# Layer 2 attention with its products taken batch by batch on a zero-padded copy of x

## The chip, the cores and the metric

The kernel runs on one core of one Trainium2 chip. The metric is the device time of one execution in microseconds, given as the median of several runs; the profile below is one execution more. Five engines work side by side and meet at semaphores: TensorE (PE in the rows, its weight loads PEld), VectorE (DVE), ScalarE (ACT), GpSimd (POOL) and SyncE (SP).

## What is computed

Four gated cross-attention blocks and four gated feed-forward blocks follow one another on `x` of 16 batches x 128 tokens x 128 features. The change is in the third attention (`L2_xattn`, an mLSTM cell with 4 heads of 32 features). Queries are the normalised x, keys and values are the context. Cut to what matters:

```python
if_in = concatenate([q, k, v], axis=-1)
ig = if_in @ igate_w + igate_b ; fg = if_in @ fgate_w + fgate_b      # one value per token and head
cs = cumsum(log_sigmoid(fg), axis=2)
log_D = where(ltr, cs - swapaxes(cs_shift), -inf) + swapaxes(ig)
max_log_D = max(log_D, axis=-1)
D = exp(log_D - max_log_D)                                            # the decays, 128 x 128 per batch and head
qk = einsum('bhsd,bhtd->bhst', qh, kh / sqrt(32))                     # the products, 128 x 128 per batch and head
C = qk * D
h = einsum('bhst,bhtd->bhsd', C / (max(abs(sum(C)), exp(-max_log_D)) + EPS), vh)
x = x + tanh(g) * layernorm_per_head(h) * (1 + out_w)
```

## The kernel before, in words

The 16 batches are worked on in four groups of four (`GB` = 4 batches, `NG` = 4 groups, index `i`). Every layer has one program per engine, and each engine runs its program in the order in which it is written; nothing reorders work. The layer here is `L2A`, after the feed-forward layer `L1F` and before `L2F`. The work of L2A's group 0, and the first steps of group 1, are written into the last turns of L1F's programs; the rest stands in `l2a_pe`, `l2a_dve`, `l2a_act` and `l2a_pool`.

For a group, with x normalised by VectorE (`norm_apply_dve`, L265) and turned by TensorE and ScalarE (L309, L315) into `m_xT[i % 2]` (features on the partitions, 4 x 128 tokens along the columns), the steps are:

- gates: `l2a_gates_pe` (L1655), then logarithms on ScalarE (L1440 to L1442), running sums `l2a_sums_pe` (L1661, L1662), a transposition `l2a_rows_pe` (L1666), the running maximum and its split in three bf16 parts on VectorE (`l2a_max_dve`, L1525 to L1531), and `l2a_back_pe` (L1670).
- decays: `l2a_decays_pe(i, h)` fills one PSUM bank with the exponents of one head for all four batches (a mask product L1679 and four bf16 products L1681), and ScalarE's `l2a_decay_act` (L1457) takes four exponentials of 128x128 from it, with a bias for each batch and head.
- products: `l2a_products_pe(i, pair)` (L1692) makes the products of two heads for four batches: eight matmuls, each on the 32 partitions of one head, with 128 columns, the two heads in turn and in two banks (`QK` = banks 3 and 5). The two heads of a pair lie on different partitions.
- `l2a_scaled_dve` (L1544) multiplies one bank of products (128x512) with the exponentials; the result is `m_c`.
- values: `l2a_values_pe` (L1702) multiplies `m_c` with the values, 33 columns to a matmul, 4 matmuls a call.
- then `l2a_weighed_dve` (L1555 to L1562), mean and variance, `l2a_out_dve` (L1577, L1579), the update of x (L321), the statistics of the group after next (L257), a power on GpSimd (`norm_pool`, L295) and the normalisation L265.

TensorE's order in a turn of `l2a_pe` is: products pair 0, decays 0 and 1, the turn of the next group's x, decays 2, values 0, gates of the next group, decays 3, values 1, products pair 1, sums of the next group, values 2, rows, values 3, back. Below, (2,1) is group 2, pair 1 of the products.

A float32 matmul stands in the trace as two records, a bf16 one and a float32 transposition as one.

GpSimd has little to do here: after L1F's weights (L2463 to L2465) it makes one power per group. `l2a_pool` is a loop of those. `k_rot` is a buffer of 128 x 2048 that layer 1's attention filled and used, and which lies idle from then on.

Of the kernel before, what the change touches and what calls it, by code (L numbers as in the profile page):

```python
# [30 lines left out]
GB = 4  # L31
# [97 lines left out]
def build(nc, x_in, ctx_in, ctxT_in, cell_in, seq_in, imask_in, pack_in, out, layers=LAYERS):  # L129
    with ExitStack() as stack:  # L130
# [44 lines left out]
        w_inv = sb("w_inv", [128, 3 * FF0 // BLOCK])  # L175
        k_rot = sb("k_rot", [128, B * D])
        kr_t = sb("kr_t", [128, GB, D])
        kr_r = sb("kr_r", [128, GB, D])
# [122 lines left out]
        def turned(l):  # L301

            return 4 * (l if l < L1A else l - 1)
# [818 lines left out]
        def l1f_pool(pool, ended):  # L1122
            norm_pool(pool, L1F, 0)
            norm_pool(pool, L1F, 1)
            pool.wait_ge(ln_rstd, normed(L1F) + 2)
            bias_pieces(pool, ended, W("l3_b2"), g_b2[:, :], b_left[:, :], b_mid[:, :]).then_inc(l3f_bias, 1)
            pool.wait_ge(l3f_bias, 1)
            ended.straight_over()
            for i in range(NG):
                if i + 2 <= NG and l1f_normed(i + 2):  # L1130
                    norm_pool(pool, *l1f_norm_of(i + 2))
                if i == 1:
                    l3f_weights_pool(pool, ended)
            if L2A < layers:
                norm_pool(pool, L2A, 1)

        def l1f_taps_dve(dve, ended, i):
# [140 lines left out]
        def l1f_pe(pe):  # L1278
# [65 lines left out]
            for i in range(NG + 2):  # L1344
# [69 lines left out]
        m_zero = work(S, p=NB)  # L1414
        m_xT = (xnT, work(GB, S))
        m_v = [work(NB, DH32 + 1) for _ in range(2)]
        m_d, m_c = work(2, GB, S), work(H4, T)
        m_den, m_abs, m_h, m_sq = work(NB), work(NB), work(NB, DH32), work(NB, DH32)
# [5 lines left out]
            l2a_nM, l2a_MT_psum, l2a_end_in, l2a_end, l2a_bias_psum, l2a_qk_psum, l2a_d, l2a_c, l2a_var, \  # L1424
            l2a_rstd = (
                sem(f"l2a_{n}") for n in "const v gates_psum g log lf cs_psum a aT_psum M nM MT_psum end_in end "
                "bias_psum qk_psum d c var rstd".split())

# [22 lines left out]

        def l2a_decay_act(act, i, h):
            act.wait_ge(l2a_bias_psum, i * H4 + h + 1)
            if i * H4 + h >= 2:
                act.wait_ge(l2a_c, i * H4 + h - 1)
            for b in range(GB):
                last = act.activation(m_d[:, h % 2, b, :], by4(DB[h % 2])[:, b, :], ACT.Exp,  # L1457
                                      bias=m_a[:, i % 2, b * H4 + h:b * H4 + h + 1])
            last.then_inc(l2a_d, 1)
# [79 lines left out]

        def l2a_scaled_dve(dve, i, h):  # L1540

            dve.wait_ge(l2a_qk_psum, i * H4 + h + 1)
            dve.wait_ge(l2a_d, i * H4 + h + 1)
            dve.scalar_tensor_tensor(m_c[:, h, :], bank[QK[h % 2]][:, :], DH32 ** -0.5,  # L1544
                                     m_d[:, h % 2, :, :].rearrange("p b s -> p (b s)"), ALU.mult, ALU.mult)\
               .then_inc(l2a_c, 1)
# [124 lines left out]

        def l2a_decays_pe(pe, i, h):

            if h == 0:
                pe.wait_ge(l2a_nM, i + 1)
            if i * H4 + h >= 2:
                pe.wait_ge(l2a_d, i * H4 + h - 1)
            out = by4(DB[h % 2])
            pe.matmul(out, identb[:, :], m_future.unsqueeze(1).to_broadcast([128, GB, S]), start=True, stop=False)  # L1679
            for b in range(GB):  # L1680
                mm = pe.matmul(out[:, b, :], onehot[:, b * H4 + h, :], m_nM[:, i % 2, :], start=False, stop=(b == GB - 1))  # L1681
            mm.then_inc(l2a_bias_psum, 1)

        def l2a_products_pe(pe, i, pair):

            if i or pair:
                pe.wait_ge(l2a_c, i * H4 + 2 * pair)
            for b in range(GB):
# [7 lines left out]
        def l2a_values_pe(pe, i, h):  # L1696
            if h == 0:
                pe.wait_ge(l2a_v, i + 1)
            pe.wait_ge(l2a_c, i * H4 + h + 1)
            for b in range(GB):  # L1700
                at = (b % 2 * H4 + h) * (DH32 + 1)
                mm = pe.matmul(bank[HV[b // 2]][:, at:at + DH32 + 1], m_c[:, h, b * S:(b + 1) * S],  # L1702
                               m_v[i % 2][:, b * H4 + h, :], start=True, stop=True)
            if h == H4 - 1:
                mm.then_inc(y_ready, 1)
# [748 lines left out]
        def l3f_weights_pool(pool, ended):  # L2454
# [11 lines left out]
            ended.straight_over()  # L2466

        def l2a_pool(pool, ended):
# [244 lines left out]
```

## Time and profile before

| | |
|---|---|
| Median of 3 runs | 740.2 us (739.33 to 741.13) |
| The profiled execution | 745.74 us, its span 744.0 us |
| Mean granted TensorE clock | 0.876 |
| TensorE busy, matmuls | 612.7 us, 82% of the span |
| VectorE / ScalarE / GpSimd busy | 510.9 / 365.5 / 164.1 us |

Times in rows are microseconds from the span's start. A busy share tells how long an engine had something in hand, not that it set the pace; the granted clock is the share of TensorE's full speed, where 1.00 is 2.4 GHz and 0.50 is 1.2 GHz. The chain that ended last is followed back from the last instruction, at each step to what released it. "issue" there is time in which the engine waited for nothing that the profile shows. Matmul durations overlap, since one begins before the one ahead has drained, so prices of matmuls are taken from the start of one group to the start of the next. In the timeline, the brackets at the end of a row hold the engine's idle time before it, and what ended it.

### The profile page before, as it was taken

How to read it: one execution, taken by the hardware profiler on the slowest of the kernel's cores; microseconds unless marked ns; L12 is line 12 of the kernel's file. 1: busy time of each engine (PE TensorE's matmuls, PEld its weight loads, DVE VectorE, ACT ScalarE, POOL GpSimd, SP SyncE). 2: the span in 40 equal slices, each digit the busy share in tenths (PEclk: the TensorE clock that was granted, in tenths of full speed). 3: DMA queues.
4: the chain of work that ended last, by engine and by line, in shares of the span. 5: the costliest groups of instructions: out<-in, count | busy, mean ns of one | idle time of the engine just before them, and what ended most of it. 6: DMA issues, size and time to landing. Idle time of an engine off the chain costs nothing.

```text
span 744.0 us, 11670 instructions
## 1 busy us (share of the span) xinstructions
PE 612.7 (82%) x4326; PEld 416.4 (56%) x4326; DVE 510.9 (69%) x1163; ACT 365.5 (49%) x855; POOL 164.1 (22%) x171
## 2 busy tenths in 40 slices
PE   4654940499997998989987879999889999999786
PEld 2543410196674665657876445656575666665465
DVE  5787798879986766655656866766645686686253
ACT  4421578380015564555233255655556777767111
POOL 3116100079851016000000022223250011000010
PEclk9865885689998999986555899999999999999799
DMA  9500000000000000000000000000000000000000
GB/s 318 255 0 0 1 0 0 0 1 1 1 1 0 1 0 1 1 1 1 0 1 1 0 0 1 2 1 1 1 1 1 2 2 1 3 2 2 1 28 30
DMA packets 3511, 12.42 MB, mean 17 GB/s; under 512 B 512, under 2 KB 640, under 8 KB 3328
## 3 DMA queue, kind: packets, MB, share of 16 engines
q1 hardware_dynamic: 3456, 11.69, 4.1%
q8 instruction: 34, 0.56, 0.3%
q14 instruction: 21, 0.17, 0.1%
HBM read 10.64 MB, written 1.05 MB: 16 GB/s over the span
## 4 chain that ended last, share of the span: by engine, by line
PE 43%; issue 27%; DVE 23%; ACT 5%; POOL 2%; DVEq 0%; POOLq 0%
PE bank L2000 3%; PE bank L782 3%; PE bank L2357 2%; PE bank L2092 2%; PE bank L2048 2%; PE bank L979 2%; PE bank L2063 2%; PE bank L2081 2%; PE bank L2366 2%; PE bank L801 2%; PE bank L1311 2%; PE bank L1296 2%; PE bank L2002 2%; DVE area L934 1%; PE bank L309 1%
## 5 line engine op out<-in xcount | busy, mean ns | idle before, releaser
L295 POOL TENSOR_TENSOR rstd<-var,minus_half 128x4 f32<-128x4 f32 x28 | 29.5, 1053 | 311.3 <-DVE var L248 311.3
L2243 ACT ACTIVATE area<-bank,area 128x128 f32<-128x128 f32 x256 | 73.1, 398 | 19.3 <-DVE area L2278 19.3
L1986 POOL TENSOR_TENSOR area<-area 128x512 f32<-128x512 f32 x32 | 32.6, 1042 | 81.8 <-DVE area L1909 81.8
L2278 DVE TENSOR_REDUCE area<-bank 128x4 f32<-128x512 f32 x64 | 41.1, 685 | 12.1 <-PE bank L2357 12.0
L1828 ACT ACTIVATE area<-bank,area 128x128 f32<-128x128 f32 x128 | 36.3, 377 | 25.2 <-DVE area L1918 25.2
L882 POOL TENSOR_TENSOR area<-ctx,k_rot 128x512 f32<-128x512 f32 x32 | 40.9, 1315 | 0.0
L2000 PE MATMUL bank<-xnT,pack 128*128 128x512 f32 x64 | 36.4, 669 | 5.1 <-DVE area L1884 2.6
L795 PE MATMUL bank<-onesb,identb 128*128 128x512 bf16 x30 | 8.8, 466 | 34.3 <-ACT area L642 34.3
L979 PEld LDWEIGHTS bank<-area,pack 128*128 128x128 f32 x256 | 30.5, 192 | 11.1 <-DVE area L934 7.7
L2366 PE MATMUL bank<-pack,area 128*128 128x128 f32 x256 | 35.2, 278 | 1.5 <-ACT area L2243 1.1
L2357 PE MATMUL bank<-area 32*128 32x512 f32 x128 | 36.1, 640 | 0.0
L1296 PE MATMUL bank<-pack,area 128*128 128x512 f32 x64 | 34.6, 622 | 0.0
L2366 PEld LDWEIGHTS bank<-pack,area 128*128 128x128 f32 x256 | 28.0, 141 | 11.6 <-issue 6.9
L2284 DVE COPY area<-bank 128x512 f32<-128x512 f32 x32 | 22.0, 689 | 17.9 <-PE bank L2366 14.9
L1311 PEld LDWEIGHTS bank<-pack,area 128*128 128x128 f32 x256 | 30.8, 192 | 6.3 <-issue 6.3
L979 PE MATMUL bank<-area,pack 128*128 128x128 f32 x256 | 31.6, 277 | 3.0 <-DVE area L934 3.0
L1189 DVE TENSOR_TENSOR area<-area 128x512 f32<-128x512 f32 x32 | 22.0, 702 | 16.8 <-ACT area L1044 13.4
L1799 ACT ACTIVATE area<-bank 128x512 f32<-128x512 f32 x28 | 16.2, 600 | 32.3 <-PE bank L2000 23.5
L1884 DVE COPY area<-bank 128x512 f32<-128x512 f32 x20 | 13.7, 690 | 26.4 <-PE bank L2000 18.4
L1044 ACT ACTIVATE area<-bank 128x512 f32<-128x512 f32 x32 | 18.5, 596 | 26.8 <-PE bank L1296 26.7
L1311 PE MATMUL bank<-pack,area 128*128 128x128 f32 x256 | 31.1, 275 | 0.0
L972 PE MATMUL bank<-area,pack 128*128 128x512 f32 x64 | 29.9, 595 | 0.9 <-DVE area L934 0.9
(348 smaller groups left out, 1515.9 us busy)
## 6 DMA issues: line engine op xcount, KB each, us to landing
pack<-in_pack SPq DMA_DIRECT2D x1, 4309.5 KB, 19.8
out<-x_all SPq DMA_DIRECT2D x4, 256.0 KB, 2.2
pack<-in_pack SPq DMA_DIRECT2D x1, 576.0 KB, 10.0
x_all<-in_x SPq DMA_DIRECT2D x2, 256.0 KB, 4.0
area<-in_cell SPq DMA_DIRECT2D x2, 256.0 KB, 4.7
area<-in_seq SPq DMA_DIRECT2D x2, 256.0 KB, 5.4
ctxT<-in_ctxT SPq DMA_DIRECT2D x2, 256.0 KB, 5.4
ctx<-in_ctx SPq DMA_DIRECT2D x2, 256.0 KB, 5.8
```

The lines of the kernel that those rows point to most:

```text
L882: pool.tensor_tensor(r_kv[:, n, :].rearrange("p (d h e) -> p d h e", d=DH8, h=8), l1a_half(v, n, False), l1a_half(k, n, True), ALU.mult).t ...
L972: pe.matmul(bank[l1a_bank(t)][:, :], W("causalT"), r_kv[:, n, :], start=True, stop=True).then_inc(l1a_sum_psum, 1)
L979: last = pe.matmul(bank[6 + i % 2][:, b * D:(b + 1) * D], W("ident"), r_m[:, b % 2, :, d * 64:(d + 1) * 64], start=(d == 0), stop=(d == DH ...
L1296: pe.matmul(bank[3 + n % 3][:, :], l1f_x1_of(i)[:, b, :], W("l1_expertT", half * 512, 512), start=False, stop=True)\
L1311: mm = pe.matmul(by4(2)[:, b, :], e_ys[:, n % 4, at:at + D], W("ident"), start=(e == 0), stop=(e == E1 - 1))
L1828: last = act.activation(t_p[:, m % 6, c, :], by4(4 + m % 4)[:, c, :], ACT.Exp, bias=t_nmax[:, m % 4, c:c + 1])
L1986: pool.tensor_tensor(t_p[:, m % 6, :, :], t_p[:, m % 6, :, :], bc(t_g[:, u % 2, half * C2:(half + 1) * C2], C2, -S), ALU.mult).then_inc(l2 ...
L2000: last = pe.matmul(out, w, xnT[:, :, :], start=True, stop=True)
L2243: last = act.activation(c_p[:, m % 4, g, :], by4(4 + m % 4)[:, g, :], ACT.Exp, bias=c_nmax[:, m % 4, g:g + 1])
L2278: dve.tensor_reduce(c_nmax[:, m % 4, :], by4(4 + m % 4), AX_X, ALU.max, negate=True).then_inc(l3a_max, 1)
L2357: pe.matmul(by4(4 + m % 4), c_qT[rows, i % 2, b * S:(b + 1) * S], c_kpad[i % 2][rows, :, b * S:(b + 1) * S], start=False, stop=True).then_ ...
L2366: last = pe.transpose(by4(2 + m % 2)[:, g, :], c_p[:, m % 4, g, :], W("ident"))
```

## The change

The loops over heads and over batches change places. One matmul per batch now makes the products of all four heads: 128 rows against 512 columns. So that heads don't mix, its moving operand is `m_xpad`, 128 x 4 x 512, which for head h holds x on that head's 32 partitions and zeros elsewhere. There are two such buffers, `k_rot` and a new one, `m_padded`. GpSimd clears both once and then fills them, one group each, by four copies of 32x512 (`l2a_padded_pool`), which wait for the turned x, and from group 2 on for the products that read the buffer last. Products wait for the copy. Decays, exponentials, scaling and values go by batches as well, with the same number and shapes of instructions on ScalarE and VectorE.

```diff
+        m_padded = sb("m_padded", [128, 4, T])
...
             if L2A < layers:
+                for k in range(2):
+                    last = pool.memset(m_xpad[k], 0.0)
+                ended(last)
+                ended.straight_over()
+                l2a_padded_pool(pool, 0)
                 norm_pool(pool, L2A, 1)
+                l2a_padded_pool(pool, 1)
...
+        m_xpad = (k_rot[:, :].rearrange("p (h t) -> p h t", h=H4), m_padded[:, :, :])
...
-        def l2a_decay_act(act, i, h):
...
-            for b in range(GB):
-                last = act.activation(m_d[:, h % 2, b, :], by4(DB[h % 2])[:, b, :], ACT.Exp,
+        def l2a_decay_act(act, i, b):
...
+            for h in range(H4):
+                last = act.activation(m_d[:, b % 2, h, :], by4(DB[b % 2])[:, h, :], ACT.Exp,
                                       bias=m_a[:, i % 2, b * H4 + h:b * H4 + h + 1])
...
         def l2a_products_pe(pe, i, pair):
 
-            if i or pair:
-                pe.wait_ge(l2a_c, i * H4 + 2 * pair)
-            for b in range(GB):
-                for h in (2 * pair, 2 * pair + 1):
-                    rows = slice(h * DH32, (h + 1) * DH32)
-                    at = (i * GB + b) * S
-                    mm = pe.matmul(by4(QK[h % 2])[:, b, :], ctxT[rows, at:at + S], m_xT[i % 2][rows, b, :], start=True, stop=True)
-                    if b == GB - 1:
-                        mm.then_inc(l2a_qk_psum, 1)
+            pe.wait_ge(l2a_padded, i + 1)
+            for b in (2 * pair, 2 * pair + 1):
+                if i or pair:
+                    pe.wait_ge(l2a_c, i * GB + b - 1)
+                at = (i * GB + b) * S
+                pe.matmul(by4(QK[b % 2]), ctxT[:, at:at + S], m_xpad[i % 2][:, :, b * S:(b + 1) * S],
+                          start=True, stop=True).then_inc(l2a_qk_psum, 1)
...
+        def l2a_padded_pool(pool, i):
+            pool.wait_ge(xnT_ready, turned(L2A) + i + 1)
+            if i >= 2:
+                pool.wait_ge(l2a_qk_psum, (i - 1) * GB)
+            for h in range(H4):
+                rows = slice(h * DH32, (h + 1) * DH32)
+                last = pool.tensor_scalar(m_xpad[i % 2][rows, h, :], m_xT[i % 2][rows].rearrange("p b s -> p (b s)"),
+                                          1.0, 0.0, ALU.mult, ALU.add)
+            last.then_inc(l2a_padded, 1)
+            pool.wait_ge(l2a_padded, i + 1)
+
         def l2a_pool(pool, ended):
-            with pool.Fori(2, NG) as i:
+            for i in range(2, NG):
                 norm_pool(pool, L2A, i)
+                l2a_padded_pool(pool, i)
```

TensorE before, in the turn of group 2, from the second call of values to back; L1702 is values, L1692 the products of pair 1, L1661 and L1662 the sums, L1666 rows:

```order
L1702 MATMUL bank<-area 128x33 [waits l2a_c]
L1702 MATMUL bank<-area 128x33 x3
L1692 MATMUL bank<-xnT,ctxT 128x128 [waits l2a_c]
L1692 MATMUL bank<-xnT,ctxT 128x128 x7
L1661 MATMUL bank<-area,pack 128x16 [waits l2a_lf]
L1662 MATMUL bank<-area,pack 128x16
L1702 MATMUL bank<-area 128x33 [waits l2a_c]
L1702 MATMUL bank<-area 128x33 x3
L1666 MATMUL bank<-pack,area 16x128 [waits l2a_a]
```

The same place now (values are L1708, the products L1699, sums L1669 and L1670, rows L1674):

```order
L1708 MATMUL bank<-area 128x33 [waits l2a_c]
L1708 MATMUL bank<-area 128x33 x3
L1699 MATMUL bank<-k_rot,ctxT 128x512 [waits l2a_c,l2a_padded]
L1699 MATMUL bank<-k_rot,ctxT 128x512 [waits l2a_c]
L1669 MATMUL bank<-area,pack 128x16 [waits l2a_lf]
L1670 MATMUL bank<-area,pack 128x16
L1708 MATMUL bank<-area 128x33 [waits l2a_c]
L1708 MATMUL bank<-area 128x33 x3
L1674 MATMUL bank<-pack,area 16x128 [waits l2a_a]
```

The place in the queue is the same; eight matmuls of 128 columns have become two of 512, with a wait for the copy.

GpSimd before, at the end of L1F's program and the start of L2A's (L2464 and L2465 round L3F's weights, L295 is the power of a normalisation):

```order
L2464 TENSOR_SCALAR pack<-pack 128x512 [waits pool_ended]
L2465 TENSOR_SCALAR pack<-pack 128x512 [waits pool_ended]
L295 TENSOR_TENSOR rstd<-var,minus_half 128x4 [waits ln_var] x2
L2469 UNCONDITIONAL_BRANCH
L2469 ISA
L295 TENSOR_TENSOR rstd<-var,minus_half 128x4 [waits ln_var]
```

And now (L296 is the power, L1137 the clearing, L2480 the copies):

```order
L2471 TENSOR_SCALAR pack<-pack 128x512 [waits pool_ended]
L296 TENSOR_TENSOR rstd<-var,minus_half 128x4 [waits ln_var]
L1137 MEMSET k_rot 128x2048
L1137 MEMSET m_padded 128x2048
L2480 TENSOR_SCALAR k_rot<-xnT 32x512 [waits xnT_ready,pool_ended]
L2480 TENSOR_SCALAR k_rot<-xnT 32x512 x3
L296 TENSOR_TENSOR rstd<-var,minus_half 128x4 [waits ln_var,l2a_padded]
L2480 TENSOR_SCALAR m_padded<-area 32x512 [waits xnT_ready]
L2480 TENSOR_SCALAR m_padded<-area 32x512 x3
L296 TENSOR_TENSOR rstd<-var,minus_half 128x4 [waits ln_var,l2a_padded]
```

The powers of groups 1, 2 and 3 of L2A, and the first of L2F, now each stand behind the copies of a group.

## Rows read from the trace of the kernel before

**Rows 1.** The page: busy time of each engine, and TensorE's granted clock by slices.

```profile
PE 612.7 (82%) x4326; PEld 416.4 (56%) x4326; DVE 510.9 (69%) x1163; ACT 365.5 (49%) x855; POOL 164.1 (22%) x171
...
PEclk9865885689998999986555899999999999999799
```

**Rows 2.** Busy time by stretches: start:end, length, busy of each engine, granted clock.

```profile
337.20:344.00 6.80, 6.66 (x66) 6.01 (x66) 2.56 (x5) 5.41 (x15) 0.00 (x0) 1.00 0.00 0
344.00:412.00 68.00, 59.03 (x324) 52.22 (x324) 43.99 (x138) 19.32 (x69) 3.02 (x3) 0.50 0.00 1
412.00:415.70 3.70, 3.70 (x6) 1.63 (x7) 2.33 (x14) 0.60 (x1) 1.01 (x1) 0.50 0.00 0
```

**Rows 3.** The chain that ended last, groups 2 and 3: start, length, what.

```profile
377.59 1.89 PE bank L1702 x8
...
383.66 2.01 PE bank L1692 x16
385.67 0.54 PE bank L1661 x2
...
388.37 0.23 PE bank L1666
...
388.62 0.42 DVE area L1525
...
398.89 0.70 DVE area L1544
...
405.80 2.06 PE bank L1692 x16
...
408.44 0.68 DVE area L1544
```

**Rows 4.** Timeline of TensorE, products and wide matmuls at either clock: start, length.

```profile
316.92 1.02 PE L1296 MATMUL bank<-pack,area 128*128 128x512 f32 x2
317.78 1.95 PE L1311 MATMUL bank<-pack,area 128*128 128x128 f32 x16
...
340.74 1.16 PE L1692 MATMUL bank<-xnT,ctxT 32*128 32x128 f32 x16
341.83 1.97 PE L1702 MATMUL bank<-area 128*128 128x33 f32 x16
...
412.02 4.21 PE L2000 MATMUL bank<-xnT,pack 128*128 128x512 f32 x5
...
415.57 4.52 PE L2000 MATMUL bank<-xnT,pack 128*128 128x512 f32 x10
```

**Rows 5.** Timeline of TensorE, idle time behind the products of pair 0.

```profile
319.66 1.16 PE L1692 MATMUL bank<-xnT,ctxT 32*128 32x128 f32 x16
321.99 1.04 PE L1327 MATMUL bank<-area,pack 128*32 128x512 f32 x2 [1.17 <-DVE area L1202]
...
352.66 1.11 PE L309 MATMUL bank<-pack,xn 128*128 128x128 f32 x4 [0.60 <-DVE xn L265]
...
355.45 1.89 PE L1702 MATMUL bank<-area 128*128 128x33 f32 x8 [0.82 <-DVE area L1544]
...
396.93 1.12 PE L309 MATMUL bank<-pack,xn 128*128 128x128 f32 x4 [2.56 <-DVE xn L265]
```

**Rows 6.** Timeline of VectorE, what waits for products and for rows.

```profile
346.30 0.41 DVE L1525 TENSOR_TENSOR_SCAN area<-area,bank 16x128 f32<-16x128 f32 x1 [1.18 <-PE bank L1666]
...
407.83 1.29 DVE L1544 SCALAR_TENSOR_TENSOR area<-bank,area 128x512 f32<-128x512 f32 x2 [4.68 <-PE bank L1692]
```

**Rows 7.** Timeline of ScalarE, x of group 0 turned.

```profile
313.73 0.59 ACT L315 ACTIVATE xnT<-bank 128x512 f32<-128x512 f32 x1
```

**Rows 8.** Groups of GpSimd's instructions over the span: busy, mean ns of one.

```profile
L2217 POOL TENSOR_SCALAR area<-area,pack 128x512 f32<-128x512 f32 x16 | 10.8, 696 | 52.8 <-ACT area L2230 52.8
L2464 POOL TENSOR_SCALAR pack<-pack 128x512 f32<-128x512 f32 x2 | 4.2, 2096 | 0.2
...
L2558 POOL MEMSET onehot<- 96x2048 bf16 x1 | 1.8, 1802 | 0.0
```

More of the change, by code:

```diff
@@ L1415, in build @@
         m_xT = (xnT, work(GB, S))
+        m_xpad = (k_rot[:, :].rearrange("p (h t) -> p h t", h=H4), m_padded[:, :, :])
         m_v = [work(NB, DH32 + 1) for _ in range(2)]
-        m_d, m_c = work(2, GB, S), work(H4, T)
+        m_d, m_c = work(2, H4, S), work(GB, H4 * S)
         m_den, m_abs, m_h, m_sq = work(NB), work(NB), work(NB, DH32), work(NB, DH32)
@@ L1424, in build @@
             l2a_nM, l2a_MT_psum, l2a_end_in, l2a_end, l2a_bias_psum, l2a_qk_psum, l2a_d, l2a_c, l2a_var, \
-            l2a_rstd = (
+            l2a_rstd, l2a_padded = (
                 sem(f"l2a_{n}") for n in "const v gates_psum g log lf cs_psum a aT_psum M nM MT_psum end_in end "
-                "bias_psum qk_psum d c var rstd".split())
+                "bias_psum qk_psum d c var rstd padded".split())
         GATES, UPTO, BEFORE, AT, MT = 0, 2 * NB, 3 * NB, 4 * NB, 4 * NB + S
@@ L1450, in l2a_end_act @@
             act.activation(m_end[:, i % 2, :], m_end[:, i % 2, :], ACT.Exp, scale=-1.0).then_inc(l2a_end, 1)
-        def l2a_decay_act(act, i, h):
-            act.wait_ge(l2a_bias_psum, i * H4 + h + 1)
-            if i * H4 + h >= 2:
-                act.wait_ge(l2a_c, i * H4 + h - 1)
-            for b in range(GB):
-                last = act.activation(m_d[:, h % 2, b, :], by4(DB[h % 2])[:, b, :], ACT.Exp,
+        def l2a_decay_act(act, i, b):
+            act.wait_ge(l2a_bias_psum, i * GB + b + 1)
+            if i * GB + b >= 2:
+                act.wait_ge(l2a_c, i * GB + b - 1)
+            for h in range(H4):
+                last = act.activation(m_d[:, b % 2, h, :], by4(DB[b % 2])[:, h, :], ACT.Exp,
                                       bias=m_a[:, i % 2, b * H4 + h:b * H4 + h + 1])
@@ L1538, in l2a_end_dve, with l2a_scaled_dve @@
                .then_inc(l2a_end_in, 1)
[L1540 to L1545, printed above, removed]
+        def l2a_scaled_dve(dve, i, b):
+            dve.wait_ge(l2a_qk_psum, i * GB + b + 1)
+            dve.wait_ge(l2a_d, i * GB + b + 1)
+            dve.scalar_tensor_tensor(m_c[:, b, :], bank[QK[b % 2]][:, :], DH32 ** -0.5,
+                                     m_d[:, b % 2, :, :].rearrange("p h s -> p (h s)"), ALU.mult, ALU.mult)\
                .then_inc(l2a_c, 1)
@@ L1670, in l2a_back_pe, with l2a_decays_pe @@
             pe.matmul(bank[R][:, MT:MT + NB], m_M, W("ident")[0:NB, 0:NB], start=True, stop=True).then_inc(l2a_MT_psum, 1)
-        def l2a_decays_pe(pe, i, h):
-            if h == 0:
+        def l2a_decays_pe(pe, i, b):
+            if b == 0:
                 pe.wait_ge(l2a_nM, i + 1)
[L1676 to L1679, printed above, removed]
-            for b in range(GB):
-                mm = pe.matmul(out[:, b, :], onehot[:, b * H4 + h, :], m_nM[:, i % 2, :], start=False, stop=(b == GB - 1))
+            if i * GB + b >= 2:
+                pe.wait_ge(l2a_d, i * GB + b - 1)
+            out = by4(DB[b % 2])
+            pe.matmul(out, identb[:, :], m_future.unsqueeze(1).to_broadcast([128, H4, S]), start=True, stop=False)
+            for h in range(H4):
+                mm = pe.matmul(out[:, h, :], onehot[:, b * H4 + h, :], m_nM[:, i % 2, :], start=False, stop=(h == H4 - 1))
@@ L1682, in l2a_decays_pe @@
             mm.then_inc(l2a_bias_psum, 1)
         def l2a_products_pe(pe, i, pair):
-            if i or pair:
-                pe.wait_ge(l2a_c, i * H4 + 2 * pair)
-            for b in range(GB):
-                for h in (2 * pair, 2 * pair + 1):
-                    rows = slice(h * DH32, (h + 1) * DH32)
-                    at = (i * GB + b) * S
-                    mm = pe.matmul(by4(QK[h % 2])[:, b, :], ctxT[rows, at:at + S], m_xT[i % 2][rows, b, :], start=True, stop=True)
-                    if b == GB - 1:
-                        mm.then_inc(l2a_qk_psum, 1)
@@ L1696, in l2a_values_pe @@
-        def l2a_values_pe(pe, i, h):
-            if h == 0:
+            pe.wait_ge(l2a_padded, i + 1)
[5 more added lines that the diff above has]
+                          start=True, stop=True).then_inc(l2a_qk_psum, 1)
+        def l2a_values_pe(pe, i, b):
+            if b == 0:
@@ L1698, in l2a_values_pe @@
                 pe.wait_ge(l2a_v, i + 1)
-            pe.wait_ge(l2a_c, i * H4 + h + 1)
-            for b in range(GB):
+            pe.wait_ge(l2a_c, i * GB + b + 1)
+            for h in range(H4):
                 at = (b % 2 * H4 + h) * (DH32 + 1)
-                mm = pe.matmul(bank[HV[b // 2]][:, at:at + DH32 + 1], m_c[:, h, b * S:(b + 1) * S],
+                mm = pe.matmul(bank[HV[b // 2]][:, at:at + DH32 + 1], m_c[:, b, h * S:(h + 1) * S],
                                m_v[i % 2][:, b * H4 + h, :], start=True, stop=True)
-            if h == H4 - 1:
+            if b == GB - 1:
@@ L2466, in l3f_weights_pool @@
             ended.straight_over()
+        def l2a_padded_pool(pool, i):
+            pool.wait_ge(xnT_ready, turned(L2A) + i + 1)
+            if i >= 2:
+                pool.wait_ge(l2a_qk_psum, (i - 1) * GB)
+            for h in range(H4):
+                rows = slice(h * DH32, (h + 1) * DH32)
[3 more added lines that the diff above has]
+            pool.wait_ge(l2a_padded, i + 1)
         def l2a_pool(pool, ended):
-            with pool.Fori(2, NG) as i:
+            for i in range(2, NG):
                 norm_pool(pool, L2A, i)
+                l2a_padded_pool(pool, i)
         def l3f_act(act, ended):
```

## The prediction

> **What bounds the kernel now.** First the page: TensorE is busy 82% of the span, no other engine over 70%, and the granted clock has one long low piece, slices 19 to 22 of 40 [rows 1]. By stretches, that piece is this layer: 1.00 up to 344.0, then 0.50 for 68 us, until 415.7 [rows 2]. So TensorE works at 1.2 GHz where the change is made, and all its prices here are needed at both levels.
>
> Then the chain. Take group 2. From 377.59 (values 0) to 388.60 (end of rows) every piece is TensorE's: 11.0 us, in which products (2,1) are 2.01. From 388.62 (the running maximum, L1525) to the next first scaling (398.89 to 399.59) it is VectorE with one power of GpSimd: 11.0 us [rows 3]. The two alternate, which gives the turn of 22.1 us (383.66 to 405.80). What lengthens TensorE's piece lengthens the turn; what TensorE does meanwhile beside VectorE's piece does not.
>
> **The change part by part.** *Products.* Full clock first: the old pair (0,1) takes from 340.74 to 341.83, that is 1.09 us; one wide float32 matmul takes from 316.92 to 317.78, 0.86 us, and two 1.72 [rows 4]. So a pair grows by 0.63. Half clock: the old pair takes from 383.66 to 385.67, 2.01 us [rows 3]. Two wide ones take twice 1.72, 3.44; L2000's first four records, two matmuls, go from 412.02 to 415.57, 3.55, the upper bound [rows 4]. A pair grows by 1.43 (at most 1.54). The instructions are fewer (16 records to 4), but the columns that pass are as many, and 16 narrow records taking 1.09 instead of 1.72 can only mean that two heads' matmuls passed side by side, which the wide form gives up.
>
> The Trainium skill (TensorE: Matmul & The Clock Gate, Part 3) has this as a rule, and it speaks against the change: a matmul on 32 rows takes as long as one on 128, and the gain of small ones comes from different row groups running at once. Were that overlap complete for two heads, the old pair would be 0.86 and 1.72, and the growth 0.86 and 1.72 instead of 0.63 and 1.43; the rows show less, and the sum goes by the rows.
>
> Now where each pair stands.
> - (0,0), at 319.66, is followed by 1.17 us in which TensorE waits for VectorE [rows 5]. Growth 0.63, hidden: 0. Without that cover it would be 0.63.
> - (1,0), (2,0), (3,0) grow by 1.43 and are followed by decays 0 and 1, then by the wait for the normalised x: 2.56 us before 396.93 for group 3 and the same for group 2 (the pattern repeats), 0.60 before 352.66 for group 1, with another 0.82 before values 0 at 355.45 [rows 5]. Together 1.42 against 1.43. Hidden: 0 for all three. The exponentials come later by as much, but VectorE reaches them only after four normalisations and the weighing.
> - (0,1), at 340.74, full clock, growth 0.63, and TensorE goes on without a gap to rows, for which VectorE waits 1.18 us until 346.30 [rows 6]. On the path. Against it stands that the clock fell at 344.0 in that run, shortly after these products. If it falls there again, the 0.63 us pushed past 344.0 run at half clock: +1.26. If the fuller matmuls keep it up for a while, the 2.3 us from 344.0 to 346.3 take half: +0.63 - 1.1 = -0.5. Between the two I take 0.1, nearer to the second, since the stretch from 337.2 to 344.0 kept 1.00 to its end [rows 2] and now gets more columns in its last part.
> - (1,1) and (2,1), half clock, wholly in TensorE's piece of the turn: +1.43 each, +2.86. Their first bank is ready after 1.72 instead of 2.01, but values 2 stand behind sums in TensorE's queue, and nothing on the path starts earlier.
> - (3,1): no sums follow. VectorE waits 4.68 us for it and does both scalings from 407.83, the second from 408.44 [rows 3, 6]. Now the second can't start before 405.80 + 3.44 + 0.15 = 409.4: +0.95. What follows on VectorE (L2A's last update, then L2F's first ones) is a chain that it sets alone, so this stays.
>
> *The clock.* After this layer it rose at 415.7, as soon as two of L2000, wide and on all rows, had gone by [rows 2, 4]. The new products are the same shape, twice per turn. When it rises as (i,1) ends, sums, values 2 and rows, 385.67 to 388.60, go at full clock: 2.93 us become about 1.47. That this work does scale shows in values: 16 records are busy for 1.97 us at full clock [rows 4], 8 records for 1.89 at half [rows 3]. So a refund is 1.47, just the price of the pair. It falls again soon, since values and gates keep the array hardly filled, as in the 68 us at 0.50, so the first half of TensorE's piece sees nothing of it. The clock's changes aren't tied to the program, so a refund may come early, late or not at all: I count one for two pairs, -1.47. Bounds: none, and both plus half a microsecond each.
>
> *GpSimd.* Two clearings of 2048 columns: 1.80 us for as many bf16 elements, at most double for float32 [rows 8], in a stretch where GpSimd makes nothing but a power before x of group 0 is turned, at 314.32 [rows 7]. Cost 0. A copy: the same form, multiply and add on 512 columns, is 0.70 us (L2217); the dearest two-step one is 2.10 (L2464) [rows 8]. I take 0.70, the same operations: four are 2.8, ready at 317.2, before TensorE asks at 319.66 [rows 5]. At 2.10 they would end at 322.7 (rival C). For the other groups x is turned 10 us and more before its products. The powers queued behind the copies are asked for after these: group 3's at 372.5 behind copies done by about 358. Cost 0.
>
> *Decays, exponentials, scalings, values*: other indices, same counts, shapes and places. Cost 0.
>
> **Sum**: 0.1 + 2.86 + 0.95 - 1.47 = 2.4 us. The profiled execution took 745.74 us, 5.5 above the median; it would be 748.1. Put on the median of 740.2 it is 742.6.
>
> **Rivals.**
> - A, *the clock more than pays* (faster). In its favour: the layer is slow only because of the clock. It decides if the rise comes while the new products still run, in groups 1 and 2, and the clock lasts to the next group's values 0. Then each pair ends 0.5 earlier (+1.43 - 1.47 - 0.5), values 0 and gates save 1.7 in one of the two following turns, (0,1) gives -0.5, (3,1) +0.5: 2 x (-0.54) - 1.7 - 0.5 + 0.5 = -2.8, 737.4. If it held the whole of TensorE's pieces, 12.4 us would become 6.2 three times, some 13 us less; against that, 2.56 us without work in every turn [rows 5]. Chance 0.14.
> - B, *no refund at all*: the clock stays at 0.50. 1.26 + 2.86 + 0.95 = +5.1, 745.3. Chance 0.25. For it: the old pair 0 and two decays stood close together too, and the clock stayed down for 68 us [rows 2]. The same page of the Trainium skill (Part 2, LDWEIGHTS) gives a weight load of 128 columns 107 ns and doesn't make it depend on the clock; by that a raised clock would give values nothing and B's sum would hold even where it rises, but the rows of values at either clock say otherwise.
> - C, *the copies are dear*: at 2.10 us each the products (0,0) start at 322.8 instead of 319.66 and push L1F's last steps, at 321.99, by 2.5: 2.4 + 2.5 = +4.9, 745.1. Chance 0.07. Decides from a copy of 1.3 us on.
> - D, *a refund for every pair*: 0.1 - 0.1 + 0.95 - 0.5 = +0.4, 740.6, no difference. Chance 0.22.
> - E, *the change doesn't do what it says*: a wide matmul with a split moving operand might run slower than L1296's. +0.2 a pair at most moves nothing; counted in B.
>
> **How the numbers follow.** My forecast has 0.32. Within 0.2%, about 1.5 us and what a measurement of this kernel can tell from no change, lie D and the low end of the forecast: 0.25. Faster is A and a sliver of D: 0.15. Slower are B, C and most of the forecast: 0.60. The range takes in B and C with the upper bound of 3.55 for a pair, up to 746.0, and reaches down to the mild end of A, 738.2.
>
> **What would show it.** The products' pair: 4 records, about 3.4 us at 0.50 and 1.7 at 1.00; if it is under 2.5 at 0.50, the premise is wrong. Rows would follow values 1 later by 1.4 where no rise comes between. The granted clock in the layer above 0.50 in short pieces that begin at the products. TensorE's wait before the turn of x (2.56 us) shrunk to about 1.1. VectorE's second scaling of group 3 about 1 us after the first. L2480 at 0.7 us, and no wait of TensorE on GpSimd. The prediction fails if the clock stays up across the layer, or if VectorE slows while GpSimd copies.

## The result, and the profile after

The changed kernel is a little faster, where the prediction had it slower: the ratio to the kernel before is 0.9944 (95% interval 0.9921 to 0.9968), with medians of 737.37 us (lowest 735.11, highest 749.02) and 742.12 us (738.74, 746.22) over 20 runs each. Run again later (below) it gave 0.9946 (0.991 to 0.9983). The ratio leaves out runs more than 1.5% above the fastest of the same kernel, 2 of 20 here and 3 of 12 later; over all runs the means are 739.2 and 742.3 us here, and 742.4 and 742.8 later.

| | before | after |
|---|---|---|
| The profiled execution | 745.74 us, span 744.0 | 740.07 us, span 738.3 |
| Mean granted clock | 0.876 | 0.896 |

The page of the changed kernel, the lines that answer to [rows 1]:

```profile
PE 610.0 (83%) x4230; PEld 403.6 (55%) x4230; DVE 511.2 (69%) x1163; ACT 365.0 (49%) x855; POOL 179.1 (24%) x189
...
PEclk9965785689998999988675699999999999999899
```

TensorE's busy time is all but the same, with 96 records fewer. The clock line differs where the layer lies: slices 19 to 22 read 8, 6, 7, 5, where they read 6, 5, 5, 5.

The same by stretches, that is [rows 2] with the 68 us cut at about its turns (start:end, length, busy time of PE, PEld, DVE, ACT and POOL, granted clock). First the kernel before:

```profile
344.00:350.20 6.20, 6.20 (x39) 5.91 (x39) 4.07 (x20) 0.21 (x1) 0.00 (x0) 0.50 0.01 3
350.20:372.40 22.20, 20.61 (x114) 17.54 (x113) 14.41 (x46) 7.73 (x28) 1.01 (x1) 0.50 0.00 1
372.40:394.50 22.10, 18.75 (x103) 16.51 (x103) 14.30 (x46) 6.73 (x25) 1.01 (x1) 0.50 0.00 1
394.50:412.00 17.50, 13.46 (x70) 12.26 (x71) 11.21 (x29) 4.64 (x17) 1.01 (x1) 0.50 0.00 1
```

And the changed kernel:

```profile
344.00:350.20 6.20, 6.14 (x29) 3.50 (x27) 4.45 (x22) 0.68 (x3) 1.01 (x1) 0.72 0.00 0
350.20:372.40 22.20, 18.42 (x83) 13.13 (x84) 15.50 (x50) 8.34 (x31) 3.45 (x5) 0.69 0.01 1
372.40:394.50 22.10, 17.72 (x87) 11.86 (x85) 15.37 (x51) 7.35 (x25) 3.45 (x5) 0.74 0.00 1
394.50:412.00 17.50, 16.37 (x55) 11.86 (x55) 10.37 (x28) 3.40 (x12) 1.01 (x1) 0.50 0.00 0
```

0.50 throughout has become 0.72, 0.69 and 0.74; only the last group still runs wholly at half clock. What that does shows in the timeline of TensorE, changed kernel (start, length, what, and in brackets the idle time before it and what ended it). L1687 and L1689 are decays, L1708 values, L1663 gates, L1669 and L1670 sums, L1674 rows, L1699 the products. Groups 0 to 2:

```profile
339.36 1.94 PE L1699 MATMUL bank<-k_rot,ctxT 128*128 128x512 f32 x4
341.13 1.87 PE L1708 MATMUL bank<-area 128*128 128x33 f32 x16
...
345.67 3.58 PE L1699 MATMUL bank<-m_padded,ctxT 128*128 128x512 f32 x4
349.09 0.38 PE L1687 MATMUL bank<-area,identb 128*128 128x512 bf16 x1
...
350.62 0.66 PE L310 MATMUL bank<-pack,xn 128*128 128x128 f32 x4 [0.48 <-DVE xn L266]
...
353.42 1.05 PE L1708 MATMUL bank<-area 128*128 128x33 f32 x8 [1.70 <-DVE area L1552]
354.30 1.04 PE L1663 MATMUL bank<-pack,xnT 128*128 128x8 f32 x8
...
357.20 3.76 PE L1699 MATMUL bank<-m_padded,ctxT 128*128 128x512 f32 x4
360.75 0.45 PE L1669 MATMUL bank<-area,pack 128*128 128x16 f32 x2
...
371.99 0.66 PE L310 MATMUL bank<-pack,xn 128*128 128x128 f32 x4 [1.66 <-DVE xn L266]
...
374.79 1.05 PE L1708 MATMUL bank<-area 128*128 128x33 f32 x8 [1.70 <-DVE area L1552]
...
379.35 3.76 PE L1699 MATMUL bank<-k_rot,ctxT 128*128 128x512 f32 x4
382.91 0.37 PE L1669 MATMUL bank<-area,pack 128*128 128x16 f32 x2
...
383.35 1.06 PE L1708 MATMUL bank<-area 128*128 128x33 f32 x8
384.24 0.27 PE L1674 MATMUL bank<-pack,area 128*16 128x128 f32 x1
```

Two things are to be seen. The prices of the products are as predicted: 339.36 to 341.13 is 1.77 us for a pair at full clock (predicted 1.72), 357.20 to 360.75 is 3.55 at half clock (3.44, at most 3.55). And **what follows the products of pair 0 is at full clock**: they begin at 345.67 at half clock, and by the decays at 349.09 the clock is up; it is still up for values 0 and gates of group 1, which take 1.05 and 1.04 us. In [rows 3] values 0 of group 2 took 1.89; here, at 374.79, 1.05. After (2,1) the clock is up too, for sums, values 2 and rows.

The last group is the one that lost, and by what was predicted. VectorE's two scalings stood together in [rows 6]; now, in VectorE's timeline:

```profile
403.69 0.69 DVE L1552 SCALAR_TENSOR_TENSOR area<-bank,area 128x512 f32<-128x512 f32 x1 [4.55 <-PE bank L1699]
405.40 0.69 DVE L1552 SCALAR_TENSOR_TENSOR area<-bank,area 128x512 f32<-128x512 f32 x1 [1.01 <-PE bank L1699]
```

Each stands behind its own matmul, the second 1.01 us after the first has ended, against a predicted loss of 0.95. On VectorE, from the start of (3,1) to the last update of x, the loss is 1.10 us (4.75 before, 5.85 now). On TensorE, from there to L2F's first projection, it is 0.54 (6.29 and 6.83), and that is what the layer's length below holds.

GpSimd's copies, the groups of its instructions from 310 to 380 us (busy, mean ns of one, idle before and what ended it), where [rows 8] offered 0.70 and 2.10 us:

```profile
L2480 POOL TENSOR_SCALAR k_rot<-xnT 32x512 f32<-32x512 f32 x8 | 5.2, 653 | 20.8 <-ACT xnT L316 20.5
L2480 POOL TENSOR_SCALAR m_padded<-area 32x512 f32<-32x512 f32 x8 | 4.9, 611 | 14.2 <-ACT area L316 13.8
```

Some 0.61 to 0.65 us each, waiting for x alone; no product waited for them.

**Where the time went.** Take the layer from the decays ahead of (0,1) to L2F's first projection, and L2F from there to the layer after it. The kernel before (the profile shown, then the one taken again later), start:end, length and so on as above:

```profile
339.75:412.02 72.27, 63.30 (x369) 56.02 (x368) 45.63 (x141) 22.27 (x80) 3.02 (x3) 0.53 0.00 1
412.02:539.62 127.60, 112.21 (x772) 70.26 (x772) 86.18 (x222) 68.43 (x187) 30.56 (x30) 0.97 0.00 1
```

```profile
339.09:411.33 72.24, 63.31 (x369) 56.02 (x368) 45.57 (x141) 22.24 (x80) 3.02 (x3) 0.53 0.00 1
```

The changed kernel:

```profile
338.46:408.43 69.97, 60.62 (x285) 43.18 (x284) 45.56 (x138) 22.45 (x82) 7.91 (x11) 0.70 0.00 1
408.43:535.45 127.02, 112.99 (x772) 70.63 (x772) 86.83 (x225) 68.24 (x187) 30.52 (x30) 0.97 0.00 1
```

The layer is 2.30 us shorter, L2F 0.58. The other 2.8 of the 5.67 us between the two executions lie outside: the layer starts 1.29 us earlier, and what stands behind L2F takes 202.9 us instead of 204.4. Such differences also stand between executions of one kernel: in six of the changed one (below) the layer starts anywhere from 338.46 to 341.74, and what stands behind L2F takes 201.2 to 203.8 us, against 204.4 in both of the kernel before. So the layer is priced here, and a good part of the difference in total time is not.

### The profile page after: what moved, and what is told of

Read it like the earlier page. It is cut to its first block, busy times and chain, and to the rows that moved or that the text cites. A ratio compares the mean times of both kernels' runs of the same rounds, so it can differ in the third digit from the quotient of the medians.

```text
span 738.3 us, 11504 instructions
## 1 busy us (share of the span) xinstructions
PE 610.0 (83%) x4230; PEld 403.6 (55%) x4230; DVE 511.2 (69%) x1163; ACT 365.0 (49%) x855; POOL 179.1 (24%) x189
## 3 DMA queue, kind: packets, MB, share of 16 engines
HBM read 10.64 MB, written 1.05 MB: 16 GB/s over the span
## 4 chain that ended last, share of the span: by engine, by line
PE 51%; DVE 25%; issue 16%; ACT 5%; POOL 1%; DMA 1%; SPq 1%; DVEq 0%; POOLq 0%
PE bank L1318 3%; PE bank L2006 3%; PE bank L783 3%; PE bank L1303 3%; PE bank L2054 2%; PE bank L2363 2%; PE bank L2008 2%; PE bank L2098 2%; PE bank L980 2%; PE bank L2087 2%; PE bank L1708 2%; PE bank L2372 2%; PE bank L2069 2%; PE bank L802 2%; PE bank L1699 2%
## 5 line engine op out<-in xcount | busy, mean ns | idle before, releaser
L296 POOL TENSOR_TENSOR rstd<-var,minus_half 128x4 f32<-128x4 f32 x28 | 29.4, 1048 | 257.3 <-DVE var L249 257.3
```

## The experiments

The theory after this result (theory 1 in the expectations): the products of pair 0 grow in a wait and cost nothing, but they raise the clock, and values 0, gates and more behind them run at twice the speed. Theory 2 is that the fuller products have nothing to do with it. One rival is that the gain comes from the order, since a scaling can start after one matmul instead of eight (an early first bank; where an expectation numbers the theories, this is 3). Another is that it comes from the form, one matmul of 512 columns instead of several of 128 (the width, 4). Ratios are to the kernel before on the same chip, in brackets the 95% interval.

### One pair padded, or both, by heads

The kernel before gets the copies, and its products, in their old order by heads, may use them. One condition is changed: `pair == 0`, `pair == 1` or always.

```diff
         def l2a_products_pe(pe, i, pair):
...
+            padded = pair == 0
+            if padded:
+                pe.wait_ge(l2a_padded, i + 1)
             for b in range(GB):
                 for h in (2 * pair, 2 * pair + 1):
-                    rows = slice(h * DH32, (h + 1) * DH32)
+                    rows = slice(0, 128) if padded else slice(h * DH32, (h + 1) * DH32)
                     at = (i * GB + b) * S
-                    mm = pe.matmul(by4(QK[h % 2])[:, b, :], ctxT[rows, at:at + S], m_xT[i % 2][rows, b, :], start=True, stop=True)
+                    x = m_xpad[i % 2][:, h, b * S:(b + 1) * S] if padded else m_xT[i % 2][rows, b, :]
+                    mm = pe.matmul(by4(QK[h % 2])[:, b, :], ctxT[rows, at:at + S], x, start=True, stop=True)
```

Pair 1 alone:

> As by_heads_padded, but only pair 1 on 128 rows. Theory 1: price 1.43 us a group at half clock, refund 1.47 where the clock rises: ratio 0.998 to 1.003, for without pair 0 few rises are in time. Theory 2: 1.004 to 1.006, slower.

Measured: 1.0061 (1.0032 to 1.009), the one variant that is slower. In its profile, the layer:

```profile
339.10:416.63 77.53, 68.79 (x368) 62.23 (x368) 46.35 (x141) 22.47 (x81) 7.92 (x11) 0.53 0.00 1
```

and TensorE's timeline in group 1 (values are L1714, the products L1704):

```profile
356.26 1.89 PE L1714 MATMUL bank<-area 128*128 128x33 f32 x8 [0.83 <-DVE area L1552]
...
362.14 3.76 PE L1704 MATMUL bank<-m_padded,ctxT 128*128 128x128 f32 x16
365.70 0.45 PE L1669 MATMUL bank<-area,pack 128*128 128x16 f32 x2
```

A pair of 3.56 us on the path, values at 1.89 ahead of it, the clock at 0.53 as before, and a layer of 77.53 against 72.27: +5.26. That is the sum of the prediction without its refund, rival B's +5.1, and theory 1 had expected a refund here as well. The widened products of pair 1 don't raise the clock by themselves in this layer. The whole profiled execution, 746.1 us, hardly shows the loss against 745.74, because L2F and what stands behind it came out 4.3 us shorter; the ratio over 12 runs does.

Pair 0 alone:

> As by_heads_padded, but only pair 0 on 128 rows; pair 1, which lies on the path, as before on 32 rows. Theory 1: pair 0 costs nothing, since VectorE's part hides it, but the clock that it raises has gone down again before the next values; so most of the gain is gone, ratio 0.997 to 1.001. If the clock raised by pair 0 is what counts, 0.988 to 0.994. Theory 2: ratio 1.000.

Measured: 0.9981 (0.9947 to 1.0015), on time no difference that can be told, and outside the 0.988 to 0.994 that was expected if the clock raised by pair 0 is what counts. But the layer took 68.23 us:

```profile
338.38:406.61 68.23, 60.40 (x369) 54.96 (x368) 46.05 (x141) 22.59 (x83) 8.34 (x11) 0.64 0.00 1
```

The clock is 0.64 instead of 0.53. No work was taken out of the layer, and its new pair 0 is longer than the old one, so what made the layer shorter by 4.0 us is the clock. 3.4 us of it are in group 1, where values 0, gates and values 1 take 1.05, 1.04 and 1.03 us, and 0.9 are around (0,1), ahead of the first widened pair of this stretch; values 0 of groups 2 and 3 still take 1.89. 1.4 of the 4 us were lost in L2F (129.01 against 127.60). What the clock does in the layer is shown here; that it pays in the total time is not.

Both:

> The kernel before, order by heads kept, but each product taken on 128 rows from the padded copy: still eight matmuls of 128 columns a pair. Theory 1 (the fuller matmuls raise the granted clock, and that is the whole gain): clock in the layer well above 0.50, pairs of 1.7 us at full and 3.4 at half clock, time as the changed kernel, 0.990 to 0.997 of before. Theory 2 (the gain is in four wide instructions instead of sixteen, or in the order by batches): slower than before by 3 to 5 us, ratio 1.004 to 1.007.

Measured: 1.0011 (0.9973 to 1.0049), layer 72.01 at 0.69, L2F 132.25. That is between what the two theories expected. The same products on 128 rows, by heads, did not show the gain of the changed kernel in these runs; what order and form have to do with it comes below.

### The clock without the change

The kernel before, its products untouched, with matmuls that nobody reads, put between decays 1 and the turn of the next x, where TensorE waits [rows 5]. They write bank 0, which is overwritten before anyone reads it. There are three in group 1's turn and five in the later ones, then seven and nine.

```diff
+        def l2a_fill_pe(pe, i):
+            for _ in range(9 if i > 1 else 7):
+                pe.matmul(by4(0), identb[:, :], m_future.unsqueeze(1).to_broadcast([128, GB, S]), start=True, stop=True)
...
+                l2a_fill_pe(pe, i)
                 if more:
                     l2a_turn_pe(pe, i + 1)
```

> The kernel before, unchanged in what it computes, with 3 (group 1) or 5 (groups 2, 3) bf16 matmuls of 512 columns that nobody reads put into bank 0 ahead of the turn of x, where TensorE waited for VectorE. Theory 1: the work hides in the wait, the clock rises in the layer at times, ratio 0.993 to 0.999. Theory 2: nothing gained, ratio 1.000 to 1.004.

Measured: 0.9966 (0.9936 to 0.9995), layer 69.08 us at 0.60. Behind the three unread matmuls of group 1 values 0 still took 1.89 us, behind the five of groups 2 and 3 1.05 and 1.18.

> before_filled with four more unread matmuls in each turn: 7 and 9. At half clock they overrun the wait by 1.5 us in groups 2 and 3 and 2.5 in group 1, at full clock they fit. Theory 1: mean clock of the runs above that of before_filled (0.8904), ratio 0.992 to 0.998. If the clock didn't depend on them: slower by 3 to 5 us, ratio 1.004 to 1.007.

Measured: **0.9893** (0.9839 to 0.9946), a median of 735.23 us over 6 runs, the lowest median of all kernels here. The gain is larger than was expected. The layer, and TensorE's timeline in it (L1649 is the filling, L1706 values, L1659 gates, L1696 products):

```profile
339.36:403.61 64.25, 60.94 (x393) 50.10 (x393) 45.60 (x141) 22.54 (x81) 3.02 (x3) 0.66 0.00 1
```

```profile
368.25 3.23 PE L1649 MATMUL bank<-area,identb 128*128 128x512 bf16 x9
371.31 0.60 PE L309 MATMUL bank<-pack,xn 128*128 128x128 f32 x4
...
373.79 1.05 PE L1706 MATMUL bank<-area 128*128 128x33 f32 x8 [1.44 <-DVE area L1544]
374.68 1.04 PE L1659 MATMUL bank<-pack,area 128*128 128x8 f32 x8
...
376.97 1.77 PE L1696 MATMUL bank<-xnT,ctxT 32*128 32x128 f32 x16
```

Nine matmuls of no use fill the wait before the turn of x, and values 0 and gates behind it take 1.05 and 1.04; values 0 take 1.05 in all three groups. The layer is 8.0 us shorter than before, with no useful instruction changed; L2F is 1.2 us longer (128.79). This is the theory by itself: in this kernel the wait in every turn is worth more filled than empty.

### Padding and filling together

Pair 0 padded, by heads, and three unread matmuls a turn, then six:

> padded_pair0 (pair 0 on 128 rows, where VectorE's part hides it; pair 1 as before on 32 rows) and three unread bf16 matmuls of 512 columns ahead of each turn of x. Theory 1: nothing added stands on the path, and the clock gets both raises, so it beats the changed kernel: ratio to before 0.986 to 0.994, and the stretch from the layer's third decays to the first projection of the next layer 65 to 68 us. If extra work off the path gives no more than padded_pair0 did: 0.997 to 1.001.

Measured: 0.99 (0.9866 to 0.9935), median 736.74, layer 64.96 at 0.70.

> pair0_filled with six unread matmuls a turn instead of three. Theory 1: the layer 62 to 65 us, ratio to before 0.983 to 0.991. If what is added now overruns the wait and the clock has no more to give: 0.990 to 0.995.

Measured: 0.9922 (0.9896 to 0.9949), layer 65.92 at 0.71, where 62 to 65 us were expected. A miss: more filling does not give more here. The ratio is in the range of the other branch, that the clock has no more to give.

The changed kernel with three unread matmuls a turn:

> The changed kernel with three bf16 matmuls of 512 columns that nobody reads, in bank 0 ahead of each turn of x, where TensorE still waits 0.5 to 2.7 us. Theory 1 (the clock pays): the clock falls later, values and gates of the next group run faster; ratio 0.985 to 0.994, at or below the changed kernel. If the clock had nothing to do with it: the same as the changed kernel or 0.5 us slower.

Measured: 0.9984 (0.994 to 1.0029), layer 68.46. Not what the theory asked for (0.985 to 0.994): the filling neither shortened the layer below the changed kernel's best (68.44, below) nor moved the ratio. In its profile values 0 take 1.05 us in group 1 and 1.89 in groups 2 and 3, just as in the best executions without filling. The three unread matmuls last 0.8 us at full clock, and TensorE still waits 3.38 and 3.72 us before the turn of x in groups 2 and 3. Whether more of them would have kept the clock up there was not tried. So filling a wait is shown to pay in the kernel before and with pair 0 padded, and not in the changed kernel.

### Order or form

First by_heads_padded (both pairs on 128 rows, all by heads) with the loops of its products exchanged, so that one head's bank is done after half of the pair:

```diff
-            for b in range(GB):
-                for h in (2 * pair, 2 * pair + 1):
+            for h in (2 * pair, 2 * pair + 1):
+                for b in range(GB):
```

> by_heads_padded with the loops of the products exchanged: the four matmuls of one head, then those of the other, so that the first bank is ready after half of the pair. Theory 3 (what by_heads_padded lacked is the early first bank, for VectorE's scaling and the sums behind it on VectorE): second half of the gain comes back, ratio 0.993 to 0.998. Theory 4 (what it lacked is the width of 512 columns, fewer and longer instructions): no better than by_heads_padded, 0.999 to 1.003.

Measured: 0.9958 (0.9921 to 0.9996).

And the changed kernel with each matmul of 512 columns as four of 128:

```diff
-                pe.matmul(by4(QK[b % 2]), ctxT[:, at:at + S], m_xpad[i % 2][:, :, b * S:(b + 1) * S],
-                          start=True, stop=True).then_inc(l2a_qk_psum, 1)
+                for h in range(H4):
+                    mm = pe.matmul(by4(QK[b % 2])[:, h, :], ctxT[:, at:at + S], m_xpad[i % 2][:, h, b * S:(b + 1) * S],
+                                   start=True, stop=True)
+                mm.then_inc(l2a_qk_psum, 1)
```

> The changed kernel with each wide matmul cut in four of 128 columns on the same 128 rows (the same columns, four times the instructions and weight loads; first bank early). Theory 3: as the changed kernel, 0.992 to 0.998. Theory 4: as by_heads_padded, 0.999 to 1.003; pairs longer than 1.72 and 3.44 us.

Measured: 0.997 (0.9935 to 1.0006). The four kernels with both pairs on 128 rows stand at 0.9944, 0.9958, 0.997 and 1.0011. Each interval overlaps the next; the first (to 0.9968) and the last (from 0.9973) don't, but they were not run side by side, and the changed kernel run again (0.991 to 0.9983) overlaps the last. Over all runs, the ratios of the means are 0.9994 (the changed kernel again), 0.9991, 1.003 and 1.0024. By time alone neither the order nor the width is shown to matter, nor shown not to.

The layer says a little more. These are the profiles of by_heads_in_turn and split_by_batches:

```profile
339.83:411.78 71.95, 62.70 (x369) 58.46 (x368) 44.23 (x136) 22.82 (x83) 7.91 (x11) 0.67 0.00 1
341.31:413.22 71.91, 62.67 (x368) 58.44 (x368) 44.20 (x136) 22.80 (x83) 7.92 (x11) 0.67 0.00 1
```

With the 72.01 of by_heads_padded, the three kernels with products of 128 columns take 71.9 to 72.0 us whatever their order. Their L2F takes 132.3 to 132.8, and three executions of the changed kernel with such an L2F (below) have a layer of 70.7. So the early first bank (theory 3) is not seen to gain anything in the layer, although both ratios came out in its ranges; the width may be worth 1.2 us, on one profile of each of the three. The order by batches with products on 32 rows was not tried.

### The same kernels again

> The changed kernel itself, on the same chip and in the same rounds as the three beside it. Both theories: 0.992 to 0.997 of before.

Measured: 0.9946 (0.991 to 0.9983), 739.72 us; but its profiled execution took 750.86. So more profiles were taken, of the kernel before and of the changed one:

> The kernel before, a second profile at another offset between program and clock changes. Theory 1: this layer is at half clock nearly throughout again, 71 to 74 us; what differs in time lies in other layers.

> The changed kernel, a third profile. Theory 1: 35 to 45 us of the layer at half clock instead of 69, 69 to 71 us long.

> The changed kernel, a fourth profile. The layer takes 69 to 71 us as in the others; if the run is one of the short ones (735 to 737 us), the layer that follows takes about 127 us or less, not 132.8, or an earlier one is shorter.

> The changed kernel, a fifth profile, with the same expectation: the layer 69 to 71 us, and a short run only with a following layer of about 127 us or less.

> The changed kernel, a sixth profile, with the same expectation: the layer 69 to 71 us, and a short run only with a following layer of about 127 us or less.

Measured: before 745.10 us, with a layer of 72.2; changed 749.41, 739.50, 749.17 and 737.28. The six profiled executions of the changed kernel (with the one shown first and the one of 750.86) fall in two kinds by their L2F. One of each, the layer and then L2F; first the fourth:

```profile
341.01:409.46 68.45, 56.30 (x284) 41.60 (x284) 45.79 (x138) 22.52 (x83) 8.43 (x11) 0.74 0.00 1
409.46:536.50 127.04, 113.08 (x771) 70.64 (x771) 86.82 (x225) 68.23 (x187) 30.52 (x30) 0.96 0.00 1
```

and the fifth:

```profile
340.04:410.79 70.75, 59.68 (x285) 43.19 (x284) 44.29 (x136) 21.98 (x80) 7.91 (x11) 0.71 0.00 1
410.79:543.57 132.78, 114.86 (x772) 72.19 (x772) 88.09 (x227) 68.56 (x187) 30.51 (x30) 0.94 0.00 1
```

In all six the layer is shorter than the 72.2 of before (68.4, 68.4, 70.0, 70.7, 70.7, 70.7). In three L2F takes 127.0, in the other three 132.8, some 5.8 us more, because about 17 us of it run at half clock instead of 9. These are the executions of 749 to 751 us, the others are those of 737 to 740. Both profiles of the kernel before show 127.6. So the changed kernel gains in the layer each time, and in part of its runs gives it back, and more, in the layer behind. Of its 36 runs 19 are below 739 us and 11 above 744; of the 87 of the kernel before that were taken beside them, 9 and 30. Over all of these the means are 740.8 and 742.8 us, a gain of 2.0, less than half of the 4.2 that the ratio tells.

The gain inside the layer has not one pattern either. In the fifth profile (and in the two others like it) values 0 of groups 1 and 2 are still at half clock (1.89 us each, from 355.00 and 377.37), and those of group 3 at full (1.05 us, from 400.83). In group 1 the clock had been up for the turn of x (352.21), but was down again before values 0. The layer of this kind is 1.5 us shorter than before.

The fourth also shows what the gain is at its best. Group 1's whole piece of TensorE, from its timeline:

```profile
356.47 1.05 PE L1708 MATMUL bank<-area 128*128 128x33 f32 x8 [0.86 <-DVE area L1552]
...
359.55 1.96 PE L1699 MATMUL bank<-m_padded,ctxT 128*128 128x512 f32 x4
...
362.61 0.27 PE L1674 MATMUL bank<-pack,area 128*16 128x128 f32 x1
```

From values 0 to rows it is 6.1 us, where the corresponding piece in [rows 3], of group 2, took 10.8 (377.59 to 388.37).

## Why the prediction was wrong, step by step

The forecast was 742.6 us and slower; measured were 737.37 and faster, below the range.

- **The prices of the products**: right, 1.77 and 3.55 us.
- **(i,0) hidden**: right as a price. The wait before the turn of x shrank from 0.60 to 0.48 us in group 1; in group 2 it was 1.66, where about 1.1 was forecast, and in group 3 2.68, since the clock was up for part of the work ahead of it.
- **(0,1)**, +0.1 between -0.5 and +1.26: the cheap end. The clock stayed up past 344, through values 3 and the start of back at 345.30, and from the decays ahead of (0,1) to rows TensorE took 5.71 us instead of 6.11.
- **(1,1), (2,1) and (3,1)**, +2.86 and +0.95: right as prices at half clock. padded_pair1 shows them with (0,1) and no refund: 5.26 us in the layer against 5.1. The last group's loss came as forecast on VectorE (1.10 us), and half of it in the layer's length (0.54). Where the clock had risen before, as in the fourth profile's group 1, the pair took 1.8, less than the 2.01 of before.
- **GpSimd**: right, 0.61 to 0.65 us a copy, no wait.
- **The clock's refund**, -1.47, "one for two pairs", with the sentence "the first half of TensorE's piece sees nothing of it": this is the step that failed. The refund that it counted did come: in each of the six profiles one of (1,1) and (2,1) began at half clock and was followed by values 2 and rows at full. In the profile shown it is (2,1), with 1.33 us from 382.91 to 384.24 where the kernel before took 2.58. But the cold sum is +5.3 (padded_pair1) and the layer came out at -2.3, so all refunds together were 7.6 us, 9.1 in the fourth profile and 6.8 in the fifth. In the profile shown, 3.7 of the 7.6 are in the first halves of the pieces: from values 0 to the products of pair 1 TensorE took 3.78 us in group 1 and 4.56 in group 2, against 6.00. 1.25 are behind (2,1), and some 1.7 around (0,1). I had looked for the rise behind the products of pair 1, where they are on the path, and had written those of pair 0 off as hidden at price 0. In price they are hidden, and they raise the clock all the same: they follow the values and rows without a gap, stretch that work into the wait, and in a part of the turns what comes after the wait runs at full clock. padded_pair1 (clock 0.53, slower) and padded_pair0 (0.64, layer 4.0 us shorter) tell the two pairs apart, and before_filled_more (8.0 us shorter) shows that work in the wait alone is enough in the kernel before. These are layers of single profiles; on total time padded_pair0 shows no gain.
- **Rivals**: A, given 0.14, had the right direction, and of its mechanism one half: the clock outlived the wait, and values 0 and gates were shorter, by 0.82 and 0.81 us in group 1, and 0.82 and 0.51 in group 2. The other half is not what happened. A let the clock rise while (1,1) and (2,1) run and last to the next values 0; behind (2,1) it rose and was down again before values 0 of group 3 (1.88 us), and the rises that helped values 0 came with (1,0) and (2,0). In three of the six profiles values 0 of groups 1 and 2 gained nothing. That A's 737.4 is the measured 737.37 is luck: A is 2.8 us below a starting level of 740.2, and measured were 4.8 us below one of 742.12, partly from outside the layer. I gave A little because of the 2.56 us without work in each turn, taken as a reason why the clock falls. It does fall there in some turns, and in others not before the work behind it was begun.
- **Put on the median of 740.2**: three runs. The 20 runs beside the changed kernel's have their median at 742.12, and 121 of the kernel before in all sessions at 743.3, so the level of the forecast was low by 2 to 3 us as well. The sign doesn't hang on it, since the ratio compares kernels on one chip.

What stays open: why three of six executions lose 5.8 us in L2F, and why what stands behind L2F is shorter in most profiles than in those of the kernel before. In L2F the clock goes one way or another (in the fifth profile it is at 0.66 from 415 to 430 us, in the fourth at 0.89), and what sets which no run here tells. Open too is whether the order by batches or the width does something of its own.

## What to carry to other kernels

Before costing work that lies in a wait at nothing, look at the granted clock there. If TensorE is at half speed, more columns on all rows in the wait can be worth more than they take: here unread matmuls in the kernel before gave 1.1%, twice what the change under study gave (the two intervals, 0.9839 to 0.9946 and 0.9921 to 0.9968, still overlap). Put such work where the engine waits, and leave the path's own matmuls short: pair 0 padded and filled gave 0.99 (0.9866 to 0.9935), both pairs padded by heads 1.0011. It is not a rule that more is better: six for three unread matmuls with pair 0 padded, and three in the changed kernel, gave nothing more. And where times hang on the clock, take several profiles of either kernel, and look at the layer behind the one that was changed.

## What was not expected of the hardware

- TensorE was busy for 59.0 of 68.0 us and yet at 0.50 all the while [rows 2]. In that stretch, with products on 32 rows and values of 33 columns, the clock never came up; it did with pair 0 widened or the waits filled. The Trainium skill (TensorE: Matmul & The Clock Gate, Part 1) has half speed as the default that the engine's activity lifts; this stretch stayed at it all the same, and no row here says why.
- Small matmuls follow the clock nearly in full: 8 records of values are 1.89 us at 0.50 and 1.05 at 1.00.
- Between executions of one kernel, 0.01 in the mean granted clock goes with about 4.5 us (101 runs of the kernel before, correlation -0.89), and the changed kernel's runs lie between 735 and 751 us.
- Eight matmuls of 128 rows and 128 columns took as long as two of 512 (3.56 and 3.55 us for a pair at half clock).
